# Step projections over 108 rows with zero weights, and the factor one of the layer 1 step sums read from PSUM

### Which function is being tuned?

```python
# layer 0, for each of K = 8 scan orders (R = 12, N = 16)
x_dbl = jnp.einsum('bkdl,kcd->bkcl', xs, x_proj_weight)
dts, Bsx, Csx = jnp.split(x_dbl, [R, R + N], axis=2)
dts = jnp.einsum('bkrl,kdr->bkdl', dts, dt_projs_weight)       # the step projection
delta = jax.nn.softplus(dts + dt_projs_bias[None, :, :, None])
# step: h = exp(delta * A) * h + delta * u * B ;  y = sum over n of h * C

# layer 1, for each of 4 directions
dt = jax.nn.softplus(dt @ W_dt + b_dt)                         # the step projection
log_dA = jnp.einsum('bld,dn->bldn', dt, A)
dB_u = jnp.einsum('bld,bln->bldn', dt, B_mat) * u[..., None]
log_decay = jnp.cumsum(log_dA, axis=1)                         # the sums of steps
decay = jnp.exp(log_decay)
h = decay * jnp.cumsum(dB_u / (decay + 1e-12), axis=1)
y = jnp.einsum('bldn,bln->bld', h, C_mat)
```

### Which lines change?

The step projections contract all 108 rows of `xdbl`; the weights of the 96 rows of B and C are set to zero once at the start. The step sums of tiles 1 and 2 read their factor one from an element of PSUM, in the bank of the row decays, in place of an SBUF tile: VectorE waits for its last scan of the unit, writes the one, waits for that write and scans. The next unit's row decay, which ScalarE writes into that bank, waits for the sum.

```diff
+def after(m):
+    j, n = UNITS1[m]
+    return (j + 1, SUMS1[n // 2 - 2]) if n in (4, 6, 8, 10) and j + 1 < J else None
...
             def dt_proj(b, l, i, j, banks=WORK):
-                w = wdt[XR:XR + R, i % 2, :] if l == 0 else wdt1[XR:XR + R, :]
+                w = wdt[:, i % 2, :] if l == 0 else wdt1[:, :]
...
-                    ins = nc.tensor.matmul(bank[:, banks[h], :], w[:, j * P:(j + 1) * P], xdbl[XR:XR + R, halves(h)],
+                    ins = nc.tensor.matmul(bank[:, banks[h], :], w[:, j * P:(j + 1) * P], xdbl[:, halves(h)],
                                            start=True, stop=True)
...
                     if m > 0:
                         act.wait_ge(S["scan1"], at("scan1", (*UNITS1[m - 1], 3), b))
+                        if after(m - 1) is not None:
+                            act.wait_ge(S["cs"], at("cs", after(m - 1), b))
                     nc.scalar.activation(whole(DECAY_ROWS), delta1[:, j, :], ACT.Exp,
...
-                def sum_of_steps(j, q):
+                def sum_of_steps(j, q, m=None):
+                    if j > 0:
+                        dve.wait_ge(S["scan1"], at("scan1", (*UNITS1[m], Q - 1), b))
+                        nc.vector.memset(bank[:, DECAY_ROWS, 0:1], 1.0).then_inc(S["ones"], note("ones", (j, q)))
+                        dve.wait_ge(S["ones"], at("ones", (j, q), b))
...
-                    ones = bank[:, HSUM, 0:1] if j == 0 else one[:, :]
+                    ones = bank[:, DECAY_ROWS if j else HSUM, 0:1]
                     nc.vector.tensor_tensor_scan(dst, ones.broadcast_to([P, T]), src, 0.0,
                                                  ALU.mult, ALU.add).then_inc(S["cs"], note("cs", (j, q)))
...
-            nc.vector.memset(one[:, :], 1.0).then_inc(setup, 1)
+            nc.vector.memset(wdt[0:XR, :, :], 0.0).then_inc(setup, 1)
+            nc.vector.memset(wdt1[0:XR, :], 0.0).then_inc(setup, 1)
```

More of the change, by code:

```diff
@@ L160, in program @@
         minus_two = sb("minus_two", [XR, 2 * N], BF16)
-        one = sb("one", [P, 1])
         cw = sb("cw", [P, 2, J, 9])
@@ L700, in _ @@
             pe.wait_ge(loaded, 16 * LOADS)
-            pe.wait_ge(setup, 9)
+            pe.wait_ge(setup, 10)
             free[0] = free[1] = None
@@ L1011, in _ @@
             nc.scalar.activation(a1[:, :], a1[:, :], ACT.Exp).then_inc(exp_a, 1)
-            act.wait_ge(setup, 9)
+            act.wait_ge(setup, 10)
             group_norm(0, 0)
@@ L1322, in scans1 @@
                     scan1(m, 3)
-                    if n in (4, 6, 8, 10) and j + 1 < J:
-                        sum_of_steps(j + 1, SUMS1[n // 2 - 2])
+                    if after(m) is not None:
+                        sum_of_steps(*after(m), m)
                 if b + 1 < images:
@@ L1397, in _ @@
             nc.vector.tensor_scalar(minus_two[:, :], pick_f[:, :], -1.0, None, ALU.mult).then_inc(setup, 1)
-            dve.wait_ge(setup, 4)
+            dve.wait_ge(setup, 5)
             nc.vector.memset(minus_two[32:64, :], 0.0).then_inc(setup, 1)
@@ L1404, in _ @@
             nc.vector.tensor_scalar(a1[:, :], a1[:, :], -1.0, None, ALU.mult).then_inc(setup, 1)
-            dve.wait_ge(setup, 9)
+            dve.wait_ge(setup, 10)
             channel_stats(0, 0, 0)
```

### Where does the old version spend its time?

How to read it: one execution, slowest core, us unless ns; L and a number is a source line. 1 busy time by engine, 2 the same in 40 slices (tenths; PEclk the granted TensorE clock), 3 DMA queues, 4 the chain that set the end, 5 groups by cost and what they waited for, 6 DMA issues and landing times.

```text
span 15581.2 us, 128529 instructions
## 1 busy us (share of the span) xinstructions
PE 12948.9 (83%) x42656; PEld 7609.0 (49%) x42656; DVE 14579.4 (94%) x8593; ACT 8921.4 (57%) x8595; POOL 13826.0 (89%) x5892
## 2 busy tenths in 40 slices
PE   7887888878888788887888878888788887888878
PEld 4553355533555335553355533555335553355533
DVE  8998999989999899998999989999899998999988
ACT  4556755557555675556755567545675456754567
POOL 7997989979899788997889978899788997899978
PEclk9999999999999999999999999999999998999999
DMA  5662256622566225662256622566226662266622
GB/s 187 214 210 101 84 190 213 210 97 83 194 213 210 96 81 196 211 212 92 81 198 214 212 91 78 203 212 210 90 78 205 212 212 89 76 206 211 211 87 76
DMA packets 696922, 2473.08 MB, mean 159 GB/s; under 512 B 79292, under 2 KB 101064, under 8 KB 696264
## 3 DMA queue, kind: packets, MB, share of 16 engines
q1 hardware_dynamic: 696264, 2464.85, 45.9%
HBM read 2448.81 MB, written 15.73 MB: 158 GB/s over the span
## 4 chain that ended last, share of the span: by engine, by line
POOL 50%; issue 17%; DVE 12%; PE 10%; DMA 8%; ACT 3%; POOLq 0%; DVEq 0%; SPq 0%; ACTq 0%
POOL room L1046 26%; DMA room<-bc_rows 8%; POOL room L1089 7%; POOL room L1055 5%; POOL room L1081 4%; POOL room L1092 4%; DVE room L1281 3%; POOL room L1036 3%; PE bank L624 3%; DVE room L1215 2%; DVE room L1223 2%; PE bank L409 2%; DVE u L1172 1%; PE bank L559 1%; DVE room L1301 1%
## 5 line engine op out<-in xcount | busy, mean ns | idle before, releaser
L1046 POOL TENSOR_TENSOR room<-room 128x1024 f32<-128x1024 f32 x3072 | 7163.8, 2368 | 0.6
L1215 DVE TENSOR_TENSOR_SCAN room<-bank,room 128x1024 f32<-128x1024 f32 x3072 | 6929.3, 2275 | 71.0 <-POOL room L1046 67.3
L559 PE MATMUL bank<-room,identity 128*128 128x256 f32 x24576 | 5969.0, 389 | 186.0 <-DVE room L1223 185.6
L559 PEld LDWEIGHTS bank<-room,identity 128*128 128x128 f32 x24576 | 4745.8, 194 | 1312.5 <-DVE room L1223 267.1
L828 ACT ACTIVATE bank<-room,a 128x1024 f32<-128x1024 f32 x3072 | 3412.6, 1115 | 3150.4 <-DVE room L1215 3133.9
L624 PE MATMUL bank<-room,identity 128*128 128x512 f32 x6144 | 3012.6, 641 | 861.3 <-DVE room L1301 725.7
L1281 DVE TENSOR_TENSOR_SCAN room<-bank,room 128x1024 f32<-128x1024 f32 x1536 | 3430.8, 2273 | 54.2 <-POOL room L1089 32.6
L1223 DVE TENSOR_TENSOR room<-room,bank 128x1024 f32<-128x1024 f32 x2304 | 2758.0, 1197 | 354.8 <-PE bank L528 341.8
L624 PEld LDWEIGHTS bank<-room,identity 128*128 128x128 f32 x6144 | 1205.2, 204 | 2668.6 <-issue 1257.6
L1089 POOL TENSOR_TENSOR room<-room 128x1024 f32<-128x1024 f32 x768 | 2225.8, 2922 | 55.2 <-ACT room L911 25.7
L528 PE MATMUL bank<-parts,pick_row 96*128 96x512 bf16 x4608 | 1387.8, 382 | 824.7 <-DVE room L1223 719.8
(11 more groups left out here) (117 smaller groups left out, 8948.0 us busy)
## 6 DMA issues: line engine op xcount, KB each, us to landing
room<-bc_rows SPq DMA_DIRECT2D x4608, 512.0 KB, 4.5
wx<-in_w_x SPq DMA_DIRECT2D x65, 162.0 KB
bc_rows<-xdbl SPq DMA_DIRECT2D x72, 128.0 KB, 5.3
pictures<-in_x SPq DMA_DIRECT2D x8, 768.0 KB, 11.4
out_x<-pictures SPq DMA_DIRECT2D x8, 768.0 KB, 7.3
win<-in_w_in SPq DMA_DIRECT2D x16, 288.0 KB, 6.1
room<-in_w_in SPq DMA_DIRECT2D x16, 288.0 KB, 5.2
room<-in_w_out SPq DMA_DIRECT2D x16, 288.0 KB, 5.8
```

Source lines behind the costliest of these rows:

```text
L559: ins = nc.tensor.matmul(dst[line][part], identity[:, :], src[line][part], start=False, stop=(n == N - 1 and line == 1))
L1046: nc.gpsimd.tensor_tensor(source0[:, g % SOURCES, :], du0[:, j, :], b_ring0[:, g % BROWS, :], ALU.mult).then_inc(S["source"], note("source ...
L1215: nc.vector.tensor_tensor_scan(run(state0[:, g % STATES, :]), run(whole(DECAY0[g % 2])), run(source0[:, g % SOURCES, :]), 0.0, ALU.mult, A ...
```

### How long did it take before?

| what | value |
|---|---|
| median of 3 runs | 15572.91 us (15564.98 to 15574.35) |
| the profiled execution | 15583.04 us, span 15581.2 us |
| VectorE (DVE) busy | 14579.4 us, 94% |
| GpSimd (POOL) busy | 13826.0 us, 89% |
| TensorE (PE) busy | 12948.9 us, 83% |
| ScalarE (ACT) busy | 8921.4 us, 57% |
| weighing by DVE (L1223), idle before it for the spread of C (L528) | 341.8 us |
| weighing by POOL (L1055), idle before it for the scan (L1215) | 276.7 us |

### What happened to the run time?

Run time went down by 1.7%.

The changed kernel took 15309.94 us (median of 4 runs, 15307.55 to 15310.82), the kernel before beside it 15568.94 us (15560.67 to 15574.35). The ratio is 0.9834, with a 95% interval from 0.9817 to 0.9851: 1.66% faster. The profiled execution has a span of 15308.9 us, 272.3 us less than before.

The account below looks back on a forecast made before the run. The prediction took VectorE and GpSimd together to bound layer 0, with VectorE busy almost throughout in layer 1's sums. Gains of 165 us (layer 0), 20 (heads) and 75 (layer 1) made 260 us: 15310 us, between 15200 and 15430.

Parts of the forecast that it names:

- Few rows as the cause of the clock: Layer 0, step projection: its 12 rows, not mostly zero weights, lower the granted clock behind it to 0.55, against 0.98 overall.
- The wait in every pass: Layer 0, VectorE at the step projection: 1.78 us of waiting falls to some 0.3, 276 us over 184 passes.
- The cap by GpSimd: Layer 0: GpSimd's own idle time, 19.4 us in 1000, limits the gain to some 180 us.
- the term for layer 0: Layer 0: 165 us counted as gained, since VectorE and GpSimd both stay nearly full.
- The heads: Starts of both layers, where projections follow one another: about 20 us gained.
- Layer 1: 64 sums with an SBUF factor speed up from 3.63 to 2.27 us: 87 us on VectorE, net 75 us.
- the waits: Layer 1: last scan's wait, write of the one and its wait cost about 0.2 us each, 13 us.
- GpSimd's own gain: Layer 1: GpSimd, slowed beside the slow sums, should gain as well; no size given.
- The late row decay: Layer 1: ScalarE's row decay waits longer, but two scans stand between it and its reader; no cost counted.
- The fear of a slower kernel: Zero-weight rows leave the clock low, ScalarE's gates come 2.5 us late in 64 units: 15650 us; slower 0.03.

### Why was the prediction right, and which of its terms were off?

**The main cause.** A step projection over 12 rows lets TensorE's granted clock fall behind it, from 2.4 to 1.2 GHz, in about six passes of ten; the state sums queued behind it then take up to twice as long, the spread of C comes late, and VectorE, one of the two full engines of layer 0, waits. With 108 rows the fall is gone. With the 108 rows alone the kernel took 15377.87 us where the kernel before took 15547.86 us, 170 us less; with the factor one from PSUM alone it took 15489.38 us, 58 us less. The whole change took off 259 us of 15568.94.

**Few rows as the cause of the clock: right, and then shown.** The prediction blamed the few rows of the projection for the fall of the clock. It read this from the order of events: a clock of 0.55 behind a 12-row projection, and full clock behind a 128-row one. The sums behind the projection are slow in 116 of 176 passes with 12 rows, in 68 with 44 rows and in none with 108 rows as the only change. Twelve rows at the other end of the array were as slow as before (15553.56 us, ratio 1.0003), so the place isn't the reason; those rows held other numbers (of B), and the rows added in the 44- and 108-row kernels meet only zero weights, so it isn't the products either. Three row counts were tried, so whether single rows count or blocks of rows was not separated. TensorE's pauses don't tell the kernels apart: in one pass of each it stood still for 0.58 us before the 12-row projection and for 0.59 us before the 108-row one, and it was busy for all 1.97 us from the start of the 12-row projection to the sums, in which the clock fell. The Trainium skill (TensorE: Matmul & The Clock Gate, Part 1) ties the clock to how busy the engine has been lately; here the clock fell although TensorE had had no gap since the projection began, and how often it fell went with the rows.

**The wait in every pass: too large.** The prediction took 1.5 us off each of 184 passes, 276 us. It took one slow pass for all of them: only 176 passes hold a projection, and the clock fell in only 116 of these. Behind those 116 VectorE waited 196 us in total, 1.7 us each in the mean; after the change 0.4 us of such waits are left in all 176. All its waits for the spread of C fell by 204.5 us (341.8 to 137.3).

**The cap by GpSimd and the term for layer 0: right in kind, a little low.** The prediction capped the gain at 180 us by GpSimd's idle time and counted 165. Layer 0 became 184.6 us shorter in the traces. The second picture shows the cap, from 100 us behind the first scan of its layer 0 to the last scan, before and after (length, busy PE, PEld, DVE, ACT and POOL, granted clock, DMA):

```profile
2098.00:3213.70 1115.70, 948.96 (x3817) 659.90 (x3815) 1087.72 (x627) 553.47 (x556) 1089.57 (x488) 0.98 0.60 209
...
2069.90:3161.60 1091.70, 921.04 (x3804) 645.51 (x3803) 1085.68 (x626) 552.24 (x554) 1088.68 (x488) 1.00 0.62 214
```

The stretch is 24.0 us shorter, and GpSimd's idle time in it went from 26.1 to 3.0 us: there was next to nothing more to gain. The 184.6 us are about 20 less than VectorE's 204.5; from the 276 us of the prediction such a cap would have taken far more. A wait put too high and a count put a little low met in one good term, and that is luck, as it is that the whole forecast of 15310 us fell on the measured 15309.94: the terms come to 272 us in the traces, to 260 in the prediction, and the medians lie 259 apart.

**The heads: right.** 20 us were forecast for the starts of the layers, where projections follow one another; outside the two layers' scans 22.5 us went away, and 17 us of it also with the 108 rows alone (1480.8 to 1463.8 us). Which instruction of the heads gave how much wasn't separated.

**Layer 1: right, the waits a little dearer.** The prediction took 87 us off the 64 sums with an SBUF factor and gave 13 us back. The sums' busy time with PSUM factors is 64 times about 2.29 us, 147 us, against 232.4 before: 86 us. The wait for the last scan, the write of the one and its wait cost 0.25 us each time instead of 0.2 (scan to sum 2.46 us against 2.21), 16 us. That leaves 70; layer 1 became 65.2 us shorter, and the last 5 us weren't traced to one cause.

**What slowed the sums.** Before, with the factor one in SBUF, a step sum of layer 1 that started at 1458.69 us ended only at 1462.9 us, 2.2 us after GpSimd's earlier product had ended at 1460.7 us; GpSimd's next product, from 1460.71 to 1465.04 us, ended 2.1 us after the sum. Each ran its usual 2.2 to 2.3 us when the other was through: they took turns. The Trainium skill (SBUF — State Buffer, Who interferes with whom) says that a VectorE instruction with two SBUF inputs and a GpSimd instruction that reads SBUF exclude each other for whole instructions; the trace agrees, and a single element read over and over as the second input is enough. With the factor in PSUM they ran side by side in 2.29 and 2.34 us.

**GpSimd's own gain: no time.** The prediction said that GpSimd should gain as well. Its instructions in layer 1 were indeed 128 us shorter in total (4357.6 to 4230.1 us), but it then waited for VectorE (52.7 us at one line that had not waited for VectorE before). The run with the factor one from PSUM alone gained 58 us and not 128: layer 1 hangs on VectorE.

**The late row decay: harmless, as said.** ScalarE's row decay of the next unit now waits for the sum (256.0 us in total, 64 times), but VectorE's scans of the units have the same idle time as before, 54.2 us.

**The fear of a slower kernel** (a clock that stays low with zero weights, and late gates) didn't come true: the clock is 1.00 behind the projections over 108 rows.

### What carries over to other kernels?

Read the granted clock behind each short TensorE job, not only over the whole: a job of few rows can slow the work that follows it, and padding the contraction with zero weights cost nothing here (1.95 us for four matmuls, in the median with 12 rows as with 108). A constant that VectorE reads beside an SBUF tile is better read from PSUM when GpSimd is busy, if the wait for the bank (0.25 us here) is less than what the collision costs (1.35 us). And when two engines are both nearly full, the gain of one is capped by the idle time of the other.

### What did the runs show of the hardware that was not expected?

The fall of the clock is not fixed by the instruction: one and the same 12-row projection was followed by full and by half clock in passes of one execution (116 of 176 slow in the trace of before). What stands ahead of the projection goes with it: there the clock fell in 97 of the 120 passes where the projection comes behind the four matmuls that start a tile's sums (L547), and in 19 of the 56 where it comes behind state sums (L559); why was not tested. The time is less even from run to run as well: the kernel before spread over 15539.69 to 15565.40 us in seven runs, the one with 108 rows alone over 15376.56 to 15378.27 us in four; that the clock is the reason was not shown. And more rows help by degrees, not all at once: 44 rows left 68 of 176 passes slow.
